# Two bias additions moved from GpSimd into matmul groups, in a four-layer gated cross-attention kernel

### Which function is being tuned?

```python
x = x + tanh(g_xattn[1]) * L1_xattn(layernorm(x), ctx, Wq, bq, Wkv, bkv, Wp, bp)
x = x + tanh(g_ffn[1])   * L1_ffn(layernorm(x), ...)
x = x + tanh(g_xattn[2]) * L2_xattn(layernorm(x), mask, ctx, ctx, Wq, bq, Wk, bk, Wv, bv)

# L1_xattn: 16 heads of 16; q, k, v and the attention weights are rounded to 8 bits
    q = x @ Wq + bq;  k, v = split(cond @ Wkv + bkv)
    attn = fake_quant(softmax(fake_quant(q * scale) @ fake_quant(k).T))
    return (attn @ fake_quant(v)) @ Wp + bp

# L2_xattn: one head, 8 batches of 128 queries and 128 keys
    Q = x @ Wq.T + bq;  K = x @ Wk.T + bk;  V = x @ Wv.T + bv
    return softmax(Q @ K.T * scale + mask) @ V
```

### What was edited?

A constant `first_row` is one in partition 0 and zero elsewhere. The biases `bp2` and `bv4` are cleared and loaded into partition 0 alone, and each output group of the two projections begins with a matmul of `first_row` by the bias. The two GpSimd passes over `x` go, and the waits on them. The pads are cleared once the last expert row has been added. The weight loads of layer 1 wait for the cleared biases. Counts of the shared semaphores are renumbered.

```diff
         def l0f_gpsimd(pool):
...
+            nc.gpsimd.memset(bp2[:], 0.0).then_inc(sem("small_consts"), 1)
+            nc.gpsimd.memset(bv4[:], 0.0).then_inc(sem("small_consts"), 1)
             nc.gpsimd.memset(onesf[:], 1.0).then_inc(sem("small_consts"), 1)
+            pool.wait_ge(sem("small_consts"), 5)
+            nc.gpsimd.affine_select(out=first_row[:], in_=onesf[:], compare_op=ALU.is_ge, fill=0.0, base=0,
+                                    pattern=[[0, P]], channel_multiplier=-1).then_inc(sem("small_consts"), 1)
...
         def l1x_sync(sp):
+            sp.wait_ge(sem("small_consts"), 4)
...
-                             (bp2[:], A["l1_bp"].rearrange("(o n) -> o n", o=1).to_broadcast([P, D]))):
+                             (bp2[0:1, :], A["l1_bp"].rearrange("(o n) -> o n", o=1))):
...
-        def add_bias(pool, bias, gate, nth):
-
-            nc.gpsimd.tensor_scalar(bias, bias, tg[:, gate:gate + 1], None, ALU.mult).then_inc(sem("pool_steps"), 1)
-            pool.wait_ge(sem("pool_steps"), nth)
-            for t in range(NT):
-                nc.gpsimd.tensor_tensor(x[:, t, :], x[:, t, :], bias, ALU.add).then_inc(sem("x_biased"), 1)
...
-            pool.wait_ge(sem("xn_ready"), NT * 3)
+            moe0.wait(pool, "added", NT * K0)
             nc.gpsimd.memset(qa2.rearrange("p t h r -> p (t h) r")[:, :, 3 * HD2:ROWS], 0.0).then_inc(sem("pads2_ready"), 1)
...
-            pool.wait_ge(sem("xn_ready"), NT * 3)
-            pool.wait_ge(sem("l1x_loaded"), L1X_LOADS)
-            add_bias(pool, bp2[:], 1, 1)
...
             for t in range(NT):
                 ps = bank[4 + t // 2][:, t % 2 * D:(t % 2 + 1) * D]
+                nc.tensor.matmul(ps, first_row[:], bp2[:], start=True, stop=False)
                 for c in range(DC):
-                    last = nc.tensor.matmul(ps, oT2[:, c, t * P:(t + 1) * P], wp2[:, c, :], start=(c == 0), stop=(c == DC - 1))
+                    last = nc.tensor.matmul(ps, oT2[:, c, t * P:(t + 1) * P], wp2[:, c, :], start=False, stop=(c == DC - 1))
...
-            dve.wait_ge(sem("x_biased"), NT)
...
-                if not self.earlier:
-                    dve.wait_ge(sem("x_biased"), 2 * NT)
...
-                             (bv4[:], A["l2_bv"].rearrange("(o n) -> o n", o=1).to_broadcast([P, D]))):
+                             (bv4[0:1, :], A["l2_bv"].rearrange("(o n) -> o n", o=1))):
...
                 ps = bank[t // 2][:, t % 2 * D:(t % 2 + 1) * D]
+                nc.tensor.matmul(ps, first_row[:], bv4[:], start=True, stop=False)
                 for c in range(DC):
-                    last = nc.tensor.matmul(ps, xnT[:, c, t * P:(t + 1) * P], wx4[:, 2, c, :], start=(c == 0), stop=(c == DC - 1))
+                    last = nc.tensor.matmul(ps, xnT[:, c, t * P:(t + 1) * P], wx4[:, 2, c, :], start=False, stop=(c == DC - 1))
...
-            add_bias(pool, bv4[:], 2, 2)
```

More of the change, by code:

```diff
@@ L692, in build @@
         onesf = sb("onesf", [P, P])
+        first_row = sb("first_row", [P, P])
         bp2 = sb("bp2", [P, D])
@@ L770, in l0f_gpsimd2 @@
             nc.gpsimd.memset(own0_expert, 1.0).then_inc(sem("small_consts"), 1)
-            pool.wait_ge(sem("small_consts"), 5)
+            pool.wait_ge(sem("small_consts"), 8)
             nc.gpsimd.affine_select(out=own0_expert, in_=own0_expert, compare_op=ALU.is_ge, fill=0.0, base=GB0 * L0,
                                     pattern=[[L0, BLOCKS0 - GB0], [-C0, E0]], channel_multiplier=1).then_inc(sem("small_consts"), 1)
-            pool.wait_ge(sem("small_consts"), 6)
+            pool.wait_ge(sem("small_consts"), 9)
             nc.gpsimd.affine_select(out=own0_expert, in_=own0_expert, compare_op=ALU.is_ge, fill=0.0, base=C0 - 1 - GB0 * L0,
@@ L934, in l0f_vector @@
             moe0.wait(dve, "rowsT_ready", len(moe0.groups) * DC)
-            dve.wait_ge(sem("small_consts"), 7)
+            dve.wait_ge(sem("small_consts"), 10)
             for g in range(len(moe0.groups)):
@@ L1095, in l1x_gpsimd @@
             nc.gpsimd.memset(identh[:], 0.0).then_inc(sem("small_consts"), 1)
-            pool.wait_ge(sem("small_consts"), 9)
+            pool.wait_ge(sem("small_consts"), 12)
             nc.gpsimd.affine_select(out=identh[:], in_=identh[:], compare_op=ALU.not_equal, fill=1.0, base=0,
@@ L1236, in l1x_tensor @@
             U = H2 * NT
-            pe.wait_ge(sem("small_consts"), 10)
+            pe.wait_ge(sem("small_consts"), 13)
             for n in range(U + LAG2):
@@ L1245, in l1x_tensor @@
             pe.wait_ge(sem("o2_ready"), H2 // GH2)
+            pe.wait_ge(sem("small_consts"), 6)
             transpose_T(pe, o2, sem("oT2_blocks"))
@@ L1703, in l1f_vector @@
             moe3.tokens_vector(dve)
-            dve.wait_ge(sem("small_consts"), 11)
+            dve.wait_ge(sem("small_consts"), 14)
             seq.step(nc.vector.tensor_tensor(ended3[0:1], bcast(first[0:1, 8:], 1, NB3), bcast(block_no[:], 2, E3), ALU.is_le))
@@ L2002, in wsum_tensor @@
             pe.wait_ge(sem("wabs_done"), 3)
-            pe.wait_ge(sem("small_consts"), 3)
+            pe.wait_ge(sem("small_consts"), 6)
             block_wait(pe, "h_ready", NB3)
@@ L2149, in output @@
                 dve.wait_ge(sem("down5_done"), t + 1)
-                dve.wait_ge(sem("x_biased"), 2 * NT + t + 1)
+                dve.wait_ge(sem("bout5_added"), t + 1)
                 seq.wait()
@@ L2172, in l2f_gpsimd @@
             pool.wait_ge(sem("xq5_ready"), 2)
-            nc.gpsimd.tensor_scalar(tbout5, bout5, tg[:, 6:7], None, ALU.mult).then_inc(sem("pool_steps"), 1)
-            pool.wait_ge(sem("pool_steps"), 5)
+            nc.gpsimd.tensor_scalar(tbout5, bout5, tg[:, 6:7], None, ALU.mult).then_inc(sem("mask6_steps"), 1)
+            pool.wait_ge(sem("mask6_steps"), 3)
             for t in range(NT):
-                nc.gpsimd.tensor_tensor(x[:, t, :], x[:, t, :], tbout5, ALU.add).then_inc(sem("x_biased"), 1)
+                nc.gpsimd.tensor_tensor(x[:, t, :], x[:, t, :], tbout5, ALU.add).then_inc(sem("bout5_added"), 1)
                 pool.wait_ge(sem("h5_shifted"), t + 1)
@@ L2186, in l3x_gpsimd @@
             pool.wait_ge(sem("l2x_loaded"), L2X_LOADS)
-            add_bias(pool, bv4[:], 2, 2)
-            nc.gpsimd.tensor_copy(mask6.rearrange("p b k -> p (b k)"), mask6u).then_inc(sem("pool_steps"), 1)
-            pool.wait_ge(sem("pool_steps"), 3)
-            nc.gpsimd.tensor_scalar(off6, mask6, -1.0, 1e30, ALU.add, ALU.mult).then_inc(sem("pool_steps"), 1)
+            nc.gpsimd.tensor_copy(mask6.rearrange("p b k -> p (b k)"), mask6u).then_inc(sem("mask6_steps"), 1)
+            pool.wait_ge(sem("mask6_steps"), 1)
+            nc.gpsimd.tensor_scalar(off6, mask6, -1.0, 1e30, ALU.add, ALU.mult).then_inc(sem("mask6_steps"), 1)
         def l3x_tensor(pe):
@@ L2203, in l3x_vector @@
             ln_vector(dve, seq, 6)
-            dve.wait_ge(sem("pool_steps"), 4)
+            dve.wait_ge(sem("mask6_steps"), 2)
             seq.step(nc.vector.tensor_reduce(valid6, mask6, AX.X, ALU.max))
```

### Where does the old version spend its time?

The page is one execution under the profiler, slowest core; times in us unless marked ns, Lnnn a source line. Parts: engine busy times, 40 slices in busy tenths (PEclk is TensorE's granted clock), DMA queues, the critical chain, the costliest instruction groups (busy, mean ns, idle before and its releaser), DMA issues.

```text
span 930.5 us, 14325 instructions
## 1 busy us (share of the span) xinstructions
PE 735.2 (79%) x5172; PEld 501.1 (54%) x5172; DVE 547.8 (59%) x1280; ACT 372.6 (40%) x673; POOL 362.7 (39%) x379
## 2 busy tenths in 40 slices
PE   5986799993668787878787992592976489999998
PEld 3444554563445555555555781362445357777776
DVE  2897847338679898989468453838676610000004
ACT  4002023222379999998620333251663122221210
POOL 2931210562727767677403714640230170000024
PEclk9997899997759988888799997696887589999999
DMA  7501217895029999999911667200003153333413
GB/s 223 193 1 46 39 37 223 214 126 54 1 40 179 170 175 167 176 167 171 204 47 46 149 125 261 67 8 1 1 31 151 51 148 109 104 105 109 155 37 118
DMA packets 139502, 103.04 MB, mean 111 GB/s; under 512 B 109744, under 2 KB 124584, under 8 KB 137386
## 3 DMA queue, kind: packets, MB, share of 16 engines
q1 hardware_dynamic: 130756, 79.36, 35.2%
q0 software_dynamic: 7760, 22.16, 11.9%
q10 hardware_dynamic: 918, 0.62, 0.2%
HBM read 65.60 MB, written 11.33 MB: 83 GB/s over the span
## 4 chain that ended last, share of the span: by engine, by line
PE 31%; issue 15%; DVE 11%; POOL 6%; ACT 4%; DMA 3%; POOLq 0%; DVEq 0%; ACTq 0%
PE psum L2295 8%; PE psum L2277 7%; DVE xnT L1400 3%; POOL both L428 2%; PE psum L1610 2%; ACT both L1293 2%; PE psum L1211 2%; PE psum L214 2%; PE psum L1889 2%; POOL both L561 1%; PE psum L1625 1%; PE psum L614 1%; POOL both L1758 1%; POOL both L2180 1%; DVE stats L142 1%
## 5 line engine op out<-in xcount | busy, mean ns | idle before, releaser
L1400 DVE TENSOR_SCALAR_CACHE_REDUCE xnT<-psum,both 128x1024 bf16<-128x1024 f32 x128 | 157.8, 1280 | 15.4 <-PE psum L1211 15.1
L1122 POOL TENSOR_SCALAR both<-both 128x1024 f16<-128x1024 f32 x128 | 133.7, 1044 | 71.3 <-ACT both L1293 63.7
L1293 ACT ACTIVATE both<-psum,both 128x1024 f32<-128x1024 f32 x128 | 153.6, 1209 | 14.1 <-DVE xnT L1400 13.6
L1211 PE MATMUL psum<-both 128*128 128x512 bf16 x256 | 89.4, 438 | 29.8 <-ACT both L1293 25.8
L2362 DVE COPY both<-psum 128x256 f32<-128x256 f32 (+1 forms) x21 | 8.9, 422 | 141.9 <-PE psum L2295 141.9
L2295 PE MATMUL psum<-both 128*128 128x256 f32 (+1 forms) x384 | 85.5, 381 | 0.6 <-issue 0.6
L1232 PEld LDWEIGHTS psum<-both 128*128 128x128 f16 x1024 | 64.1, 99 | 27.0 <-issue 12.7
L2277 PE MATMUL psum<-both 128*128 128x320 f32 x256 | 75.3, 449 | 3.8 <-ACT both L549 3.8
L2331 ACT ACTIVATE both<-psum 128x320 f32<-128x320 f32 x64 | 28.0, 437 | 122.2 <-PE psum L2277 122.2
L1232 PE MATMUL psum<-both 128*128 128x16 f16 x1024 | 68.6, 172 | 10.3 <-DVE xn L1409 7.7
L2295 PEld LDWEIGHTS psum<-both 128*128 128x128 f32 (+1 forms) x384 | 65.6, 173 | 19.7 <-issue 3.7
(11 more groups left out here) (370 smaller groups left out, 1487.0 us busy)
## 6 DMA issues: line engine op xcount, KB each, us to landing
both<-in_l_experts SPq DMA_DIRECT2D x50, 384.0 KB, 3.8
both<-in_l_experts SPq DMA_DIRECT2D x16, 1024.0 KB, 5.6
grouped_y_dram<-both SPq DMA_DIRECT2D x31, 128.0 KB
ctok<-in_ctx SPq DMA_DIRECT2D x2, 1024.0 KB, 8.2
both<-kpad_dram SPq DMA_DIRECT2D x1, 2048.0 KB, 8.0
moe_xn_dram<-xn POOLq DMA_DIRECT2D x4, 512.0 KB, 3.9
moe_y_dram<-both POOLq DMA_DIRECT2D x7, 256.0 KB, 5.0
both<-both SPq DMA_TRANSPOSE x96, 3.8
```

What stands on the lines that cost most here:

```text
L1122: nc.gpsimd.tensor_scalar(r2[n % RSLOTS2], e2[:, n % ESLOTS2, :], 255.0, HALF_BASE, ALU.mult, ALU.add).then_inc(sem("r2_ready"), 1)
L1211: last = nc.tensor.matmul(bank[2 * (n % SRING2) + half], qz2[:, h % 2, h // 2, t * P:(t + 1) * P], kT2[:, h // 2, half * 512:(half + 1) * ...
L1293: nc.scalar.activation(e2[:, n % ESLOTS2, :], scores_at(n), ACT.Exp, bias=bias2[:, n:n + 1], scale=s2[:, t * H2 + h:t * H2 + h + 1], accum ...
L1400: nc.vector.tensor_scalar(scaled2[n % 2], scores_at(n), ns2[:, t * H2 + h:t * H2 + h + 1], None, ALU.mult, ALU.min, accum_out=bias2[:, n:n ...
```

### How fast was the old version?

| | |
|---|---|
| median of 3 runs | 932.59 us (931.73 to 935.39) |
| profiled execution, own time | 932.59 us |
| its span | 930.5 us |
| PE busy | 735.2 us (79%) |
| DVE (VectorE) busy | 547.8 us (59%) |
| ACT (ScalarE) busy | 372.6 us (40%) |
| POOL (GpSimd) busy | 362.7 us (39%) |

### What happened to the run time?

The kernel now needs 1.0% more time.

| | before | after |
|---|---|---|
| median | 933.99 us (4 runs) | 943.85 us (941.5 to 945.82, 4 runs) |
| profiled span | 930.5 us | 941.6 us |
| PE busy | 735.2 us | 735.4 us |
| POOL busy | 362.7 us | 343.9 us |

The ratio is 1.0102, 95% interval 1.0076 to 1.0129: 9.5 us slower, worked out as 0.0102 times 933.99. A difference in us given behind a ratio is worked out from the ratio.

What follows compares the result with a forecast made beforehand. It took VectorE and PE to bind before layer 1's cross-attention rounds, then PE at that layer's end and in layer 2's value projection. 3.5 + 2.2 - 2.9 + 5.8 = +8.6 us gave 941.0 us, range 935.0 to 944.0.

Steps and rivals of the forecast that it cites:

- the memset term: Layer norm before layer 1's cross-attention rounds: pad memsets, started at the last expert addition, delay VectorE's small steps and the projection, +5.8 us.
- the gain from the removed pass: Quantising of the first half, layer 1: without the GpSimd bias pass beside it, VectorE's six differing operations get back 2.9 us.
- The value projection of layer 2: Eight added 256-column float32 bias matmuls on PE, all on the chain: +3.5 us.
- The output projection of layer 1: Eight added bias matmuls; VectorE paces the last two banks, the third comes later than VectorE wants it: +2.2 us.
- The step that failed: Layer norm, layer 1: VectorE operations between SBUF tiles wait out a running GpSimd memset, read from 2.90 us against 1.21.
- The prediction's way to no real slowing: Layer 1 norm: small steps slip between the memsets undelayed, leaving 3.5 + 2.2 - 2.9, about 935.4 us; within 0.5% had 0.25.

### Why was the prediction nearly right, and where its steps were off?

The measured outcome is 943.85 us against 933.99 us, a ratio of 1.0102 (1.0076 to 1.0129); the prediction was 941.0 us with a range of 935.0 to 944.0. The direction and most of the size came from the right place, the added matmuls. The rest of the agreement is in part luck: the mechanism of the memset term was wrong in one step that hardly changed its number, the gain from the removed pass rests on when the memsets run, and a low clock in one stage was not in the sum.

**The main cause is the sixteen added float32 bias matmuls on PE.** Put alone into the kernel before, as matmuls that add zero, they made it 940.95 us against 933.57 us, ratio 1.0069 (1.0047 to 1.009), or 6.4 us. Taken out of the changed kernel, they left 935.96 us, a ratio of 1.0012 (0.9989 to 1.0036) for 1.0102, so 8.4 us less.

**The value projection of layer 2, forecast +3.5 us.** Eight matmuls more beside sixteen of the same size, all on the path. The stage went from 7.07 to 10.52 us, +3.45, in every trace that has the matmuls, and stayed at 7.07 in every one without. The chain of waits of the changed kernel has PE alone from 617.54 to 627.92 us, so all of it is paid. Half as many instructions again of the same size, on the engine that binds, is a term that can be read exactly.

**The output projection of layer 1, forecast +2.2 us.** The forecast let only a part of the 3.5 us count, because VectorE paces the end of this stage. Where the trace shows the high clock at its start, the stage, from the first matmul to the first tile of the next norm, took 8.1 us without the bias matmuls (three traces) and 10.3 us with them (one trace): +2.2. In the changed kernel's own trace it was 11.9 us. The rows of its PE say why, the first tile against a later one (the matmuls of L1250 are the two products of a tile):

```profile
466.91 1.91 PE L1250 MATMUL psum<-wp,both 128*128 128x256 f32 x4
...
471.92 1.03 PE L1250 MATMUL psum<-wp,both 128*128 128x256 f32 x4
```

PE came into this stage at the low clock there. Windows of the changed kernel, all engines (PE, PEld, DVE, ACT, POOL busy, then the granted clock):

```profile
463.00:466.00 3.00, 1.86 (x10) 1.46 (x8) 0.00 (x0) 2.54 (x5) 0.00 (x0) 0.50 0.94 311
466.00:469.00 3.00, 3.00 (x7) 2.42 (x8) 0.00 (x0) 1.15 (x1) 0.00 (x0) 0.50 0.43 146
469.00:473.00 4.00, 4.00 (x20) 3.49 (x19) 1.52 (x4) 0.00 (x0) 0.00 (x0) 0.98 0.00 0
```

Until 469 us the granted clock is 0.50, which is the 1.2 GHz level, and near 1.00 (2.4 GHz) behind it. The kernel before with only its memsets moved has no bias matmuls and also shows 10.4 us in this stage. The low clock at its start is therefore worth about 2.3 us with no bias matmul in it; it was seen in four of eight traces, with and without bias matmuls, and the forecast had no term for it. In the two of the four that have added matmuls the stage took 11.9 and 12.4 us, about 2 us over the 10.3 us at the high clock.

**The pad memsets, forecast +5.8 us.** The mechanism was right in kind: GpSimd memsets that start at the last expert addition hold up the layer norm on VectorE. The norm's last four tiles took 6.85 us for 1.39. With one wait put back, so that the memsets follow the norm, the changed kernel went to 938.91 us, ratio 1.0064 (1.0035 to 1.0093), some 3.5 us faster by intervals that overlap. The step that failed is that all the small VectorE steps between SBUF tiles would wait out a memset; the row that it was read from, 2.90 us for 1.21, is a one-input `tensor_scalar`. The small steps with two SBUF inputs and 4 columns took 0.16 us in the middle of a memset, and the reciprocal 0.18 us; only the `tensor_scalar` steps waited, 1.18 us for 0.17 in one case, and two of the norm's last four tiles 2.62 and 3.67 us for 0.41. The number hardly changed by this, which is luck: whichever steps wait, the norm ends behind the last memset, here at 240.56 us behind 239.77. The prediction's way to no real slowing, small steps that slip through undelayed, came true for most of the small steps and did not bring the 935.4 us priced for it, because the tiles behind them waited. That the `tensor_scalar` steps waited fits the second kind, though no row names their mode. The same section of the Trainium skill agrees with the other row of this case: the two-input step of the quantising, 1.79 us beside the GpSimd bias pass, which does read, and 1.22 us without it. In the trace the projection began 6.2 us later, at 241.31 for 235.15, of which 1.4 us was there before the memsets (the last expert addition ended at 230.75 for 229.36). So the term was 4.8 us at the place where 5.8 was forecast.

That delay is not all paid. From the last expert addition to the first attention round, the traces show 35.6 us in the changed kernel with its memsets put back late, and 39.4 us in the changed kernel: 3.8 us, near the 3.5 us of the timed runs.

**The removed bias pass, forecast -2.9 us.** The forecast was that VectorE's quantising, slowed by the pass beside it, would get 2.9 us back. The operations did become faster one by one. But the forecast took this gain and the memsets' delay as independent, and they are not. In the kernel before with only the memsets moved, the pass is still there, and it ends at 250.8 us, as the quantising begins at 250.7; the whole stretch from the last addition to the rounds is 39.5 us, as in the changed kernel (39.4 us) where the pass is gone. In the traces its removal gains only where the memsets are late: 35.6 us for that stretch, against 37.3 to 39.2 us in three traces of kernels with late memsets and the pass. The timed runs settle neither. With late memsets and sixteen added matmuls, the kernel without the passes gave 1.0064 and the one with them 1.0069, 0.5 us apart and inside both intervals. With early memsets and no added matmuls, the kernel without the passes gave 1.0012 (935.96 us) and the one with them 1.0036 (938.09 us), 2.1 us apart, with intervals that overlap.

**The sum.** The two parts run alone give 6.4 us (matmuls) and 3.4 us (memsets moved; 0.8 to 6.0 by its interval), together 9.8 us against 9.5 us measured. The forecast was 5.7 + 2.9 = 8.6 us for the matmuls and for all the rest. Taken apart the other way, from the changed kernel, the matmuls are 8.4 us and the rest 1.1 us (-1.0 to 3.4). By both ways the matmuls cost somewhat more than the 5.7 us of the forecast, which still lies inside the interval of the 6.4 us (4.4 to 8.4). The forecast started from a median of 932.59 us (3 runs), 1.4 us under the 933.99 us of the result; half of the 2.85 us between 941.0 and 943.85 us lies there.

**What stays open.** In the router of the last layer, untouched by the change, the matmuls took 3.7 to 4.1 us in the three traces of kernels that have late memsets and both passes, and 6.8 us at a granted clock of 0.50 in the five others. The kernel with only the memsets moved is among the five, though nothing near that stage differs in it, so the work of the stage isn't the cause; whether the arrival time of the stage is, or chance, no run here tells. It is 3 us in the profiled runs, and is a part of their 11.1 us difference in span; the medians differ by 9.9 us. Both profiled runs of the kernel before (932.59 and 932.29 us) lie at the low end of its runs, which go up to 941.06 us. The 3.4 us of the kernel with only the memsets moved may hold some of the router too, so that the comparison with one wait put back, where the router took 6.8 us on both sides, is the better measure of the memsets.

### What carries over to other kernels?

Work taken off an engine that nobody waits for is worth what it did to its neighbours, no more: here nothing waited for the GpSimd passes, and the matmuls in their place went onto the path, with all of 3.45 us in one projection and about 2.2 of 3.5 us in the other. Before a bias is folded into a matmul group, see whether PE binds in that stage, and multiply the time of one such matmul by their number; a float32 bias of one useful row took PE 0.43 us, as much as each full product of the same shape. Large GpSimd memsets belong where VectorE is idle or reads PSUM (an addition from PSUM took 0.69 us in the middle of a memset in the kernel before, and 0.69 us with GpSimd idle in the changed one). Before one is moved earlier, look for `tensor_scalar` operations of VectorE between SBUF tiles at its new place.

### What did the runs show that was not expected?

- A GpSimd memset holds up VectorE by kind of operation, not by size: a `tensor_scalar` of 4 columns took 1.18 us for 0.17, while two-input operations of 4 columns beside the 3.51 us memset took 0.16 us, and a reciprocal 0.18 us.
- Faster matmuls can make a stage slower. In one trace of eight the first layer's matmuls took 3.70 us for 6.06, GpSimd's additions behind them began 2.5 us earlier and fell upon a layer norm, and the norm took 5.62 us for 2.67. VectorE's next step came 3.8 us later than in the kernel before.
- The granted TensorE clock at the start of a short stage differs from trace to trace of nearly the same program. The same router took 3.73 us or 6.83 us, and the same output projection with VectorE's work behind it 8.1 us or 10.4 us, without a change in their code. A stage's difference of 2 to 3 us between two single traces is no evidence until the clock of the stretch has been compared.
- A second set of runs of the unchanged kernel gave a ratio of 1.0011 (0.9987 to 1.0035), and its single runs went from 932.29 to 941.06 us.
